# Moving the weight product between two tiles of the values stage, with six row tiles transposed by DMA

**Profiler page.** One profiled execution on the slowest core, in us unless ns is written; L12 is line 12 of the kernel. 1 busy time (PEld: TensorE's weight loads), 2 busy tenths in 40 slices (PEclk: granted clock), 3 DMA queues, 4 the chain that ended last, 5 costly groups with the idle time before them and its releaser, 6 DMA issues.

```text
span 343.0 us, 5615 instructions; the slowest of 8 cores (340.2 to 343.0 us)
## 1 busy us (share of the span) xinstructions
PE 333.0 (97%) x1782; PEld 164.5 (48%) x1782; DVE 204.8 (60%) x381; ACT 115.7 (34%) x216; POOL 79.5 (23%) x46
## 2 busy tenths in 40 slices
PE   8699999999999999999999999999999999999995
PEld 8554455554444444444454544444444454444443
DVE  1675876740444444331345477787887878878885
ACT  1344544331000000121265333435434434435570
POOL 0004200001000000000022055252553535543563
PEclk9899999999999999999999999999999999999999
DMA  6999999944400000061053157654667456795316
GB/s 163 291 321 333 228 234 216 164 145 127 120 1 0 2 0 2 0 131 58 0 119 101 32 115 143 157 153 112 175 176 179 127 147 113 180 189 132 84 61 247
DMA packets 44732, 45.25 MB, mean 132 GB/s; under 512 B 33824, under 2 KB 34080, under 8 KB 44704
## 3 DMA queue, kind: packets, MB, share of 16 engines
q1 hardware_dynamic: 41488, 38.61, 42.4%
q0 software_dynamic: 3216, 6.29, 9.9%
HBM read 31.52 MB, written 8.39 MB: 116 GB/s over the span
## 4 chain that ended last, share of the span: by engine, by line
PE 88%; DMA 4%; issue 2%; DVE 2%; ACT 2%; SPq 0%; DVEq 0%; ACTq 0%
PE psF L394 25%; PE psF L499 17%; PE psF L515 16%; PE psBF L535 13%; PE psBF L482 8%; PE psF L428 4%; DMA xbuf<-x 4%; PE psF L408 3%; PE psBF L378 2%; PE psF L548 1%; DVE st L695 0%; DVE st L600 0%; ACT xqf L860 0%; ACT xq L864 0%; ACT Vt L822 0%
## 5 line engine op out<-in xcount | busy, mean ns | idle before, releaser
L340 POOL TENSOR_TENSOR x1b<-x,bb_sb 128x1024 f32<-128x1024 f32 x15 | 35.3, 2351 | 164.8 <-DVE x L687 164.8
L499 PE MATMUL psF<-xnT,QT 128*128 128x512 bf16 (+3 forms) x320 | 61.4, 347 | 0.0
L515 PE MATMUL psF<-Vt,AT_sb 128*128 128x512 bf16 x272 | 61.3, 379 | 0.0
L874 ACT ACTIVATE A_sb<-psF,st 128x1024 bf16<-128x1024 f32 (+7 forms) x24 | 20.6, 861 | 84.1 <-DVE st L656 78.6
L535 PE MATMUL psBF<-wqt_sb,xqT 128*128 128x512 bf16 x208 | 47.3, 379 | 0.3 <-DVE xqT L791 0.3
L499 PEld LDWEIGHTS psF<-xnT,QT 128*128 128x128 bf16 x320 | 30.2, 98 | 30.5
L394 PE MATMUL psF<-wv_sb,xnT 128*128 128x512 bf16 x192 | 43.4, 379 | 0.0
L515 PEld LDWEIGHTS psF<-Vt,AT_sb 128*128 128x128 bf16 x272 | 26.0, 98 | 29.7 <-issue 0.5
L687 DVE SCALAR_TENSOR_TENSOR x<-psF,st,xr 128x512 f32<-128x512 f32 x32 | 23.3, 747 | 17.1 <-PE psF L515 16.5
L652 DVE TENSOR_REDUCE st<-psF 128x1 f32<-128x1024 f32 (+7 forms) x24 | 21.5, 911 | 18.1 <-PE psF L499 12.1
L535 PEld LDWEIGHTS psBF<-wqt_sb,xqT 128*128 128x128 bf16 x208 | 20.3, 98 | 24.8 <-issue 0.7
(11 more groups left out here) (79 smaller groups left out, 329.8 us busy)
## 6 DMA issues: line engine op xcount, KB each, us to landing
xr<-x SPq DMA_DIRECT2D x16, 512.0 KB, 4.5
y<-outf SPq DMA_DIRECT2D x14, 512.0 KB, 3.3
xbuf<-x SPq DMA_DIRECT2D x13, 512.0 KB, 12.3
wkT_sb<-wv SPq DMA_DIRECT2D x4, 512.0 KB, 13.3
Wm<-wv SPq DMA_DIRECT2D x4, 512.0 KB, 17.4
wqT_sb<-wqT POOLq DMA_DIRECT2D x4, 512.0 KB, 26.2
wkT_sb<-wkT POOLq DMA_DIRECT2D x4, 512.0 KB, 28.7
wqt_sb<-wqt POOLq DMA_DIRECT2D x1, 2048.0 KB, 8.9
```

Source lines behind the costliest of these rows:

```text
L340: g.tensor_add(x1b_of(h)[:], x1[h % 2][:], bb[:]).then_inc(sem["s_x1b"], 1)
L499: ins = te.matmul(psS[k][:, b:b + n], QT[:, kc * S + ti * 128: kc * S + (ti + 1) * 128], xnT[:, c0:c0 + n], start=(kc == 0), stop=(kc == K ...
L515: ins = te.matmul(psMM[:, sl * 512:(sl + 1) * 512], AT_sb[h % 2][:, jj, :], Vt[:, jj * D + sl * 512: jj * D + (sl + 1) * 512], start=(jj = ...
L874: s.activation(A_sb[i % 2][:, lo * 128:hi * 128], psS[k][:, 0:(hi - lo) * 128], AF.Exp, scale=1.0 / 32.0, bias=stt[:, 2:3], accum_out=stt[ ...
```

**Old kernel.**

| what | value |
|---|---|
| time, median of 3 runs | 344.17 us (343.5 to 344.29) |
| profiled execution: its own time | 344.74 us |
| profiled execution: span of the slowest core (core 3) | 343.0 us |
| spans of the eight cores | 340.2 to 343.0 us |
| TensorE matmul busy | 333.0 us (97%) |
| VectorE busy | 204.8 us (60%) |
| ScalarE busy | 115.7 us (34%) |
| GpSimd busy | 79.5 us (23%) |
| share of TensorE in the chain that ended last | 88% |
| busy share of the DMA engines, 40 to 50, 60 to 70, 70 to 80 us | 1.04, 1.00, 0.33 |

**Task.**

```python
def reference(x, Wk, Wq, Wv, weight_q, weight_scale, bias):   # x: (8, 2048, 1024) f32
    xn = layernorm(x)
    K, Q, V = xn @ Wk, xn @ Wq, xn @ Wv
    scores = where(causal, Q @ K.T / sqrt(1024), -inf)
    x = x + softmax(scores) @ V
    xn = layernorm(x)
    x_scale = maximum(max(abs(xn), axis=-1), 1e-6) / 127.0
    x_q = clip(round(xn / x_scale), -128, 127)
    return x + (x_q @ weight_q.T) * x_scale * weight_scale + bias
```

**Patch.** The values of tiles 0 to 9 come first, then the 16 groups of M, then the values of tiles 10 to 15. The rows of tiles 10 to 15 are loaded once the last pair of Wq has landed; when normalized, each is transposed by a DMA into xnT, without TensorE and without the copy from PSUM. ScalarE empties the banks of M as well as those of the values, with the steps of tiles 10 to 15 between its copies. The load of the quantized weights waits for values and M. Near the start, ScalarE takes the reciprocal deviation of tile 5 before the copies of groups 4 and 5.

```diff
+NTD = 10
+NV1 = 2 * NTD
...
-    groups += [("v", t, sl) for t in range(NT0, NT) for sl in range(2)]
+    groups += [("v", t, sl) for t in range(NT0, NTD) for sl in range(2)]
     groups += [("m", ac, sl) for sl in range(2) for ac in range(KC)]
+    groups += [("v", t, sl) for t in range(NTD, NT) for sl in range(2)]
...
+        def n_xT(t):
+            return len(range(t, NTD - 1, -3))
...
-            for t in range(5, NT):
+            for t in range(5, NTD):
                 load_rows(t)
+
+            sy.wait_ge(sem["d_wq3"], 16)
+            for t in range(NTD, NT):
+                load_rows(t)
+            for t in range(NTD, NT):
+                sy.wait_ge(sem["s_xn"], t + 1)
+                sy.dma_start_transpose(
+                    xnT[:].rearrange("p (c s) -> p c s", s=S)[:, :, t * 128:(t + 1) * 128],
+                    xnbuf[t % 3][:]).then_inc(sem[f"d_xT{t % 3}"], 16)
...
-            g.wait_ge(sem["s_grp"], NV)
+            g.wait_ge(sem["s_grp"], NV + NM)
             g.dma_start(wqt[:].rearrange("p (c d) -> p c d", d=D),
...
-            for t in range(NT0, NT):
+            for t in range(NT0, NTD):
...
                 group(2 * t)
-                if t + 1 < NT:
+                if t + 1 < NTD:
                     transposes(t + 1)
                 group(2 * t + 1)
-            six_groups(NV, ["d_wq", "d_wk"])
-            for g in range(NV + NQB, NV + NM):
+            six_groups(NV1, ["d_wq", "d_wk"])
+            for g in range(NV1 + NQB, NV1 + NM):
                 group(g)
-            te.wait_ge(sem["s_evW"], NM // 2)
+            for t in range(NTD, NT):
+                te.wait_ge(sem[f"d_xT{t % 3}"], 16 * n_xT(t))
+                group(NM + 2 * t)
+                group(NM + 2 * t + 1)
+            te.wait_ge(sem["s_evV"], NV1 + NM)
             for g in range(NV + NM, NV + NM + NQ):
-                if g == NV + NM + KC // 2:
-                    te.wait_ge(sem["s_evW"], NM)
                 group(g)
...
-                wait(v, "s_trx", t - 2)
+                if t - 3 < NTD:
+                    wait(v, "s_trx", t - 2)
+                else:
+                    v.wait_ge(sem[f"d_xT{t % 3}"], 16 * n_xT(t - 3))
...
-            copy_out(NT - 1)
-            for n, (kind, c, b4) in enumerate(groups[NV:NV + NM + NQ]):
-                v.wait_ge(sem["s_grp"], NV + n + 1)
-                v.tensor_copy(grp_dst(kind, c, b4), psQ((NV + n) % NQB)).then_inc(sem["s_evW"], 1)
+            copy_out(NTD - 1)
+
+            stats(NTD)
+            for t in range(NTD, NT):
+                if t + 1 < NT:
+                    stats(t + 1)
+                normalize(t)
+            for g in range(NV + NM, NV + NM + NQ):
+                v.wait_ge(sem["s_grp"], g + 1)
+                v.tensor_copy(grp_dst(*groups[g]), psQ(g % NQB)).then_inc(sem["s_evW"], 1)
...
-            copy_values((4, 5))
             rstd(NT0 + 1)
-            copy_values((6, 7))
+            copy_values((4, 5, 6, 7))
             copy_out(NT0 + 1)
...
-            for t in range(NT0, NT):
+            for t in range(NT0, NTD):
                 copy_values((2 * t, 2 * t + 1))
-                if t + 3 < NT:
+                if t + 3 < NTD:
                     rstd(t + 3)
+
+            for n in range(NM):
+                copy_values((NV1 + n,))
+                if n in (1, 3, 5, 6, 7, 8):
+                    rstd(NTD + (1, 3, 5, 6, 7, 8).index(n))
+            copy_values(range(NV1 + NM, NV + NM))
```

More of the change, by code:

```diff
@@ L43 @@
     "d_x0", "d_x1", "d_x2", "d_x3", "d_x4", "d_x5",
-    "d_xr0", "d_xr1", "d_y0", "d_y1", "d_AT0", "d_AT1", "d_xqT0", "d_xqT1",
+    "d_xT0", "d_xT1", "d_xT2", "d_xr0", "d_xr1", "d_y0", "d_y1", "d_AT0", "d_AT1", "d_xqT0", "d_xqT1",
     "s_zero", "s_eps", "s_bn", "s_stat", "s_ln", "s_rstd", "s_xn",
@@ L384, in bank_free @@
                 if g >= NQB:
-                    if g - NQB < NV:
+                    if g - NQB < NV + NM:
                         te.wait_ge(sem["s_evV"], g - NQB + 1)
                     else:
-                        te.wait_ge(sem["s_evW"], g - NQB - NV + 1)
+                        te.wait_ge(sem["s_evW"], g - NQB - NV - NM + 1)
             def group(g):
@@ L489, in scores @@
                     if i == 0:
-                        te.wait_ge(sem["s_evW"], NM + NQ - 2 + 2 * k)
+                        te.wait_ge(sem["s_evW"], NQ - 2 + 2 * k)
                     wait(te, "s_exp", half_left(i, k))
@@ L634, in vector_program @@
             cast_wv(7)
-            for t in range(NT0 + 1, NT):
+            for t in range(NT0 + 1, NTD):
                 stats(t)
```

**Effect.** Run time went down by 0.84%.

| | before | after |
|---|---|---|
| time, median | 344.23 us | 341.16 us |
| profiled execution: span of the slowest core | 343.0 us (core 3) | 339.4 us (core 2) |
| spans of the eight cores, mean | 341.2 us | 338.1 us |
| TensorE matmul busy | 333.0 us | 326.3 us |

The ratio of the times is 0.9916, 95% interval 0.9900 to 0.9931: faster by 0.84%, which is 2.9 us of 344.23; the medians differ by 3.07 us. The two busy totals of TensorE don't give the gain: the change takes 48 transposes away (1782 weight loads before, 1734 after), but of the matmuls after only 1702 are on record, so 32 records are missing.

The account below looks back on a forecast made before the run. From 32 to 135 us TensorE is never out of work, so its number of instructions counts. Transposes -2.7, reordering -0.4 and stalls +0.2 give -2.9 us, 344.17 to 341.3 us, range 340.0 to 343.2 us.

Parts of the forecast that it names:

- Main cause: Values stage, tiles 10 to 15: 0.45 us of TensorE transposes per tile goes away, 6 x 0.45 = 2.7 us, all on the path.
- ScalarE's reordering: Before tile 5's transposes: 1.08 us of copies leave the normalization's way, TensorE idled about 0.5 us there; 0.4 us gained.
- The weights in time: Weight product: with rows held back, last pair lands about 61.5 us, perhaps 63 or 64, wanted at 64.4 us; before, 71.2.
- the 0.2 us that I had set aside for stalls: Weight product: released rows share the engines with the rest of Wk; perhaps a stall on some cores, 0.2 us lost.
- The forecast's strongest way to lose: Weight product: last weights hardly move from 71.2 us, their queue itself slow; TensorE stands about 6 us, 347.2 us; slower 0.07.
- The DMA transposes: Tiles 10 to 15: each transfer takes 3.1 us, all six done near 80 us, tile 10's wanted at about 84 us.
- The sum: Whole kernel: -2.7 - 0.4 + 0.2 = -2.9 us, from 344.17 to 341.3 us.

**Why the prediction was right.**

**Main cause.** Six sets of TensorE transposes, 0.45 us each, left an engine that was never idle there. From the transposes of tile 5 to the scores it took 99.95 us before and 97.26 us after, 2.69 us less, where 6 x 0.45 = 2.70 was forecast. With everything else of the change in place and the transposes put back on TensorE, the stretch took 99.97 us: all that this stretch gained comes from the transposes, none from the new order. Device time bears it out less sharply (342.93 us with them back, 341.16 without, not timed in the same rounds). The mean span of the eight cores, over all executions that count, was 341.24 us before, 340.30 with the transposes back and 338.03 after. By it the transposes are 2.3 of 3.2 us, ScalarE's reordering 0.5, and another 0.4 us or so came from outside the stage, with the rest of the change; where it comes from stays open, and the prediction has no term for it.

**ScalarE's reordering.** Forecast: 0.4 us, from the idle time in front of tile 5's transposes, which in the kernel before is the 0.46 us at the end of this line (timeline, core 3):

```profile
35.58 0.61 PE L378 MATMUL psBF<-x0i,xnbuf 128*128 128x128 bf16 x8 [0.46 <-DVE xnbuf L609]
```

The stretch between the transposes of tile 4 and tile 5 fell from 4.43 to 3.93 us, so 0.5 us, and on seven of eight cores nothing stands in it now but matmuls. Alone, the reordering took the kernel from 344.25 to 343.62 us (ratio 0.9981, 0.9964 to 0.9998) and the stretch to 4.05 us, since three cores still waited 0.2 to 0.3 us: how much of the 0.5 us an execution gets differs.

**The weights in time.** Forecast: with six row tiles held back, the last pair of the weights lands near 61.5 us or, where the released rows share the engines with it, at 63 or 64, against a want at 64.4. Measured on the slowest core: 61.1 us, wanted at about 63.3 (the weight product started at 55.5 us, and three pairs of 2.6 us each come before the last). The rows were issued from 58.5 us on, when Wq was in, and hardly got in its way: up to 60 us their queue moved 6 packets. So the 0.2 us that I had set aside for stalls there was too much: no core waited for weights. One core of eight waited 0.3 us for a PSUM bank, as ScalarE held its copy back for the row statistics of tile 10. But the margin was thin. Worked out in the same way it is 2.2 us on the slowest core and 0.1 to 1.9 us on the others, 0.1 us on core 5: that not one core stood was in part luck. What holding the rows back is worth shows where they are loaded early, ahead of the weights: the last pair landed at 71.4 us, TensorE stood 5.4 to 8.2 us, and the kernel took 351.42 us. The forecast's strongest way to lose, a weight queue slow by itself, is refuted by the same pair of numbers, 61.1 and 71.4 us.

**The DMA transposes.** Forecast: 3.1 us each, all six done near 80 us, wanted from 84. Measured on the slowest core: 3.2 to 4.9 us, issued from 68.7 to 79.2 us, done at 82.6 us, wanted from 83.2 on, one tile per 3.45 us; over all cores 3.0 to 6.5 us. They are cheap only there, behind the loads: with the values of all 16 tiles in the old order and the weights' and rows' loads in flight, tile 10's took 20.9 us, TensorE stood 17.5 us, and the kernel took 362.65 us.

**The sum.** Forecast -2.7 - 0.4 + 0.2 = -2.9 us; in the traces -2.69 - 0.50 = -3.2 us for the stage, and in the time -2.9 us by the ratio (0.9900 to 0.9931) or -3.07 by the medians. Two differences of a few tenths, 0.1 us too little for the reordering and 0.2 us for a stall that did not come, lie on the same side; the first is no larger than what the reordering's worth varies by. The mean span fell by 3.2 us (341.24 to 338.03 us), as the stage did. The time of the slowest core also depends on how late that core begins the stage: tile 4's transposes begin between 28.2 and 31.1 us over the cores of the two profiled executions.

**What to carry to other kernels.**

Where one engine is never idle, price a change by the instructions that leave it, and then check every transfer that is to replace them against the time at which it is wanted. An offload to DMA has a place in time: in the same kernel it gave 2.7 us behind the loads and, with the reordering, cost 18 us in front of them. Before moving work up, ask what it needs and what stands ahead of that in the queues; here the order of the groups gave nothing by itself in the stage, but it opened the stretch in which the transposes were free, and only with the later tiles' loads held back: without that the kernel took 351.42 us.

**What the runs showed of the hardware that was not expected.**

- A transpose by DMA of 128x1024 bf16 landed in 3.0 to 6.5 us behind the loads, and in 20.9 us when it was issued among them (tile 10's, with the transposes by DMA in the old order), while loads of 512 KB under the like load took 8.3 to 9.2 us in the kernel before. The Trainium skill (DMA: Bandwidth & Descriptors, "Queues, rings and completion order") says that each DMA engine goes round between its queues packet by packet. The counts agree: with both queues at work, three windows of 4 us had 302 small packets (about 250 bytes) beside 307 large ones (about 1900), 312 beside 311 and 319 beside 319. By packets a transpose is the larger transfer: 1056 for 0.26 MB, where 524 carried 1.89 MB of rows. No run changed the size of the packets alone, so that this is why the transposes were slow is an inference from the counts; a part of the 20.9 us was rows issued ahead of them in their own queue.
- The same transfer moved 0.26 MB in 1.4 us of the 16 engines' time, about 190 GB/s, while the rows' loads moved 1.89 MB in 5.85 us, 323 GB/s. The Trainium skill (Advanced Engine Details and Errata, "X-Bar Transpose (TRN2)") calls transposing DMAs as fast as regular ones; in these traces they were not, though the rows come from another memory and in larger packets.
- The granted clock fell to 0.50 (1.2 GHz) behind waits that were short. With the rows of tiles 10 to 15 loaded ahead of the weights, TensorE stood 1.5, 3.3 and 3.4 us on the slowest core, with 2.75 us of matmuls between the waits, and the last 12 matmuls took 5.28 us. Of the 11.5 us by which the stage grew on that core, 8.2 were waits and 2.9 slower matmuls: 2.5 in these 12 and 0.4 in the 80 behind them (17.81 us, not 17.43).
